# First attention on 64-row tiles of TensorE, with the side work of a tile dealt out anew

### What does this kernel compute?

```python
q = rotary(x @ Wq) * SCALE            # per head, 64 wide
kv = rotary(x @ Wkv)                  # keys and values are the same
lkv = layernorm(own window + window before) * ln_local
gkv = layernorm(segment sums of kv, weighted by softmax(kv @ Wproj)) * ln_global
sim = concat([q @ gkv.T (64 segments), q @ lkv.T (2 x 128 keys)])   # with masks
out = softmax(sim) @ concat([gkv, lkv])
x = layernorm(x + out @ Wout + bout)
```

### What was edited?

The rotation of the queries moves from the product into side work as for the keys: project 512 columns, multiply by cosine and sine on VectorE, add on GpSimd, then turn two pairs of heads at a time into rows 0 to 63 and 64 to 127. Queries and keys of a pair then stand once, one head in each half of the rows, and local and segment keys stand in one row, so a head's scores are one product of 320 columns on 64 rows. The segment part of the values is done by head, in 64-column halves. ScalarE copies a turned pair of pairs in one instruction instead of four. One turn of keys or queries stands in each step. VectorE's and GpSimd's side work is spread anew, segment sums come one step sooner, segment keys are copied at the end of the tile, the second half of the bias addition is done in the next tile, and the addition of epsilon moves from GpSimd into VectorE's variance.

```diff
-    qT = sb("qT", [P, 2, H0, P])
-    KT = sb("KT", [P, H0, RING * P])
-    KG = sb("KG", [P, H0, NSEG])
+    qT = sb("qT", [P, 2, PAIRS, P])
+    KT = sb("KT", [P, PAIRS, KROW])
...
+        def q(n, np_, half):
+            if half == 0:
+                pe.wait_ge(rot_products, 2 * n + 1)
+            else:
+                pe.wait_ge(e0_done, n + 1)
+            pe.matmul(ps_r[:, :], xT[:, np_, :], wq[:, half * 512:half * 512 + 512],
+                      start=True, stop=True).then_inc(q_ready, 1)
...
+        def query_turn(n, j):
+            pe.wait_ge(qr_done, 2 * n + j // 2 + 1)
+            for k in range(2):
+                h = 4 * j + 2 * k
+                mm = pe.transpose(ps_k[:, k * P:(k + 1) * P], qr[:, h:h + 2, :].rearrange("p h d -> p (h d)"),
+                                  ident[:, :])
+            mm.then_inc(turn_ready, 1)
+
+        def side_turn(t, p):
+
+            pe.wait_ge(turn_copied, 8 * t + p + TURNS)
+            if p in (0, 2, 3):
+                keys_turn(t, max(p, 1))
+            elif p in (1, 4):
+                query_turn(t, {1: 2, 4: 3}[p])
+            elif p == 7:
+                keys_turn(t + 1, 0)
+            else:
+                query_turn(t + 1, p - 5)
...
-        def scores(t, par, p, slots, w):
-            if p % 2 == 0:
-                pe.wait_ge(kt_copied, 16 * t + 4 + 2 * p)
-            pe.wait_ge(q_done, 4 * (t + 1))
-
+        def scores(t, par, p, w):
             if p >= 2 or not is_first(t):
                 pe.wait_ge(exp_done, PAIRS * t + p - 1)
             bank = ps_s[p % 2]
             for a in range(2):
-                h = 2 * p + a
                 pe.matmul(bank[:, a, 0:KEYS], identb[:, :], masks[:, bass.ds(w, 1), a, :].rearrange("p a k -> p (a k)"),
                           start=True, stop=False)
-                for k, slot in enumerate(slots):
-                    at = LOCAL[a] + k * P
-                    pe.matmul(bank[:, a, at:at + P], qT[:, par, h, :], KT[:, h, bass.ds(slot * P, P)],
-                              start=False, stop=False)
-
-        def seg_scores(t, par, p):
-            bank = ps_s[p % 2]
-            if p == 0:
-                pe.wait_ge(kg_copied, t + 1)
             for a in range(2):
-                h = 2 * p + a
-                mm = pe.matmul(bank[:, a, GLOB[a]:GLOB[a] + NSEG], qT[:, par, h, :], KG[:, h, :], start=False, stop=True)
+                rows = slice(DH * a, DH * a + DH)
+                at = (KLOC, 0)[a]
+                if a == 0 and p % 2 == 0:
+                    pe.wait_ge(turn_copied, 8 * t + {0: 3, 2: 4, 4: 6, 6: 8}[p])
+                if a == 0 and p == 0:
+                    pe.wait_ge(kg_copied, t + 1)
+                mm = pe.matmul(bank[:, a, 0:KEYS], qT[rows, par, p, :], KT[rows, p, at:at + KEYS],
+                               start=False, stop=True)
             mm.then_inc(scores_ready, 1)
...
-            pe.matmul(ps_o[:, at:at + P], gV[:, par, p, :], pT[:, 4 * P:5 * P], start=True, stop=False,
-                      skip_group_check=True)
+            for a in range(2):
+                pe.matmul(ps_o[DH * a:DH * a + DH, at:at + P], gV[:, par, p, a * DH:(a + 1) * DH], pT[:, 4 * P:5 * P],
+                          start=True, stop=False, skip_group_check=True)
...
                 for p in range(PAIRS):
-                    if p == 5:
-                        logit_turn(n)
-                    scores(t, par, p, slots, t % WIN)
-                    if p:
-                        seg_scores(t, par, p)
-                    if p == 1:
+                    scores(t, par, p, t % WIN)
+                    if p == 0:
+                        kv(n, np_, 0, i + par)
+                    elif p == 1:
                         kv(n, np_, 1)
-                    elif p == 2:
-                        q(n, np_, 1)
-                    elif p == 3:
-                        q(n, np_, 3)
-                    elif p == 6:
-                        pk_turn(n)
                     if p >= 2:
                         values(t, par, p - 2, i)
                     elif not is_first(t):
                         values(t - 1, np_, p - 2 + PAIRS, None)
-                    if p == 0 and not is_first(t):
-                        seg_turn(t)
+                    if p == 4:
+                        logit_turn(n)
+                    elif p == 5:
+                        pk_turn(n)
                     if p == 0 and is_first(t):
-                        keys_turn(t, 2)
+                        side_turn(t, 0)
                     elif p == 0:
-                        turn(t - 1, PAIRS - 1, (t, 2))
+                        turn(t - 1, PAIRS - 1, (t, 0))
                     else:
-                        turn(t, p - 1, {1: (t, 3), 6: (n, 0), 7: (n, 1)}.get(p))
+                        turn(t, p - 1, (t, p))
                     if p == 0:
-                        seg_scores(t, par, p)
-                    if p == 0:
-                        kv(n, np_, 0, i + par)
-                    elif p == 1:
                         q(n, np_, 0)
-                    elif p == 2:
-                        q(n, np_, 2)
-                    elif p == 3 and not is_first(t):
+                    elif p == 4:
+                        q(n, np_, 1)
+                    elif p == 5:
+                        seg_sums(n)
+                    elif p == 2 and not is_first(t):
                         out_proj(t - 1, np_)
-                    elif p == 6:
-                        seg_sums(n)
+                    elif p == 7:
+                        seg_turn(n)
...
+        def copy_turn(t, p, own, other):
+            act.wait_ge(turn_ready, 8 * t + p + TURNS + 1)
+            if p in (1, 4):
+                j = {1: 4, 4: 6}[p]
+                dst, scale = qT[:, own, j:j + 2, :], DH ** -0.5
+            elif p in (5, 6):
+                dst, scale = qT[:, other, 2 * p - 10:2 * p - 8, :], DH ** -0.5
+            elif p in (0, 2, 3):
+                j = 2 * max(p, 1)
+                dst, scale = KT[:, j:j + 2, KLOC + own * P:KLOC + own * P + P], 1.0
+            else:
+                dst, scale = KT[:, 0:2, KLOC + other * P:KLOC + other * P + P], 1.0
+            act.activation(dst, ps_k.rearrange("p (k t) -> p k t", k=2), ACT.Copy, scale=scale).then_inc(turn_copied, 1)
...
+        def add_query(n, half):
+            pool.wait_ge(q_products, 2 * n + half + 1)
+            if not is_first(n):
+                pool.wait_ge(turn_ready, 8 * n - 6 if half == 0 else 8 * n)
+            hs = heads(half)
+            pool.tensor_tensor(qr[:, hs, :], rcq[:, hs, :], rsq[:, hs, :], ALU.add).then_inc(qr_done, 1)
...
-                    if p == 1:
+                    norm(t, p)
+                    if p == 0:
                         add_halves(n, 0)
+                    elif p == 1:
+                        add_halves(n, 1)
+                        weigh(n)
+                    elif p == 2:
+                        add_query(n, 0)
                     elif p == 3:
+                        deviation(n)
+                    elif p == 4:
                         keep_values(t, par, 1)
-                    elif p == 4:
-                        deviation(n)
                     elif p == 5:
                         gain(n, 0)
-                    norm(t, p)
-                    if p == 1:
-                        add_halves(n, 1)
-                    elif p == 2:
-                        weigh(n)
-                    elif p == 5:
+                        add_query(n, 1)
+                    elif p == 6:
+                        seg_deviation(n)
                         gain(n, 1)
-                    elif p == 6:
+                    elif p == 7:
                         keep_values(n, 1 - par, 0)
-                    elif p == 7:
-                        seg_deviation(n)
...
+        def rotate_query(n, w, half):
+            dve.wait_ge(q_ready, 2 * n + half + 1)
+            if not is_first(n):
+                dve.wait_ge(qr_done, 2 * n)
+            hs = heads(half)
+            r = ps_r[:, :].rearrange("p (h d) -> p h d", h=8)
+            c = cosn[:, bass.ds(w, 1), :].to_broadcast([P, 8, DH])
+            h = DH // 2
+            s0 = sinn[:, bass.ds(w, 1), 0:h].to_broadcast([P, 8, h])
+            s1 = sinn[:, bass.ds(w, 1), h:DH].to_broadcast([P, 8, h])
+            dve.tensor_tensor(rcq[:, hs, :], r, c, ALU.mult)
+            dve.tensor_tensor(rsq[:, hs, 0:h], r[:, :, h:DH], s0, ALU.mult)
+            dve.tensor_tensor(rsq[:, hs, h:DH], r[:, :, 0:h], s1, ALU.mult).then_inc(q_products, 1)
...
-                    if p == 0 and not is_first(t):
-                        copy_segments(t, t % WIN)
-                    elif p == 4 and not is_first(t):
-                        residual(t - 1)
+                    maxima(t, p)
+                    if p == 0:
+                        rotate(n, w, 0)
+                    elif p == 1:
+                        rotate(n, w, 1)
+                    elif p == 2:
```

(207 more changed lines are left out.)

22 lines of the change are left out of this document (4 added, 18 removed).

### What does the profiler show before the change?

The page is one execution under the profiler, slowest core; times in us unless marked ns, Lnnn a source line. Parts: engine busy times, 40 slices in busy tenths (PEclk is TensorE's granted clock), DMA queues, the critical chain, the costliest instruction groups (busy, mean ns, idle before and its releaser), DMA issues. The chain is left out here.

```text
span 2486.4 us, 49941 instructions
## 1 busy us (share of the span) xinstructions
PE 2142.9 (86%) x15146; PEld 1446.4 (58%) x15146; DVE 1741.1 (70%) x4280; ACT 1272.5 (51%) x2668; POOL 1057.1 (43%) x1578
## 2 busy tenths in 40 slices
PE   3999999999999999999976559999999999996486
PEld 2777878778778788787753323333333333325354
DVE  3666766666666666676646668999998999935375
ACT  1555555555555555555531105676676676771143
POOL 3766666667666666676643311000000000004586
PEclk9999999999999999999976758999999999996599
DMA  4010110110101101111011141211211211003221
GB/s 131 25 47 24 45 46 23 46 41 27 46 23 46 46 23 46 37 31 46 23 61 51 67 69 30 30 19 25 29 19 22 33 19 19 1 1 128 68 62 42
DMA packets 102920, 100.43 MB, mean 40 GB/s; under 512 B 48309, under 2 KB 89144, under 8 KB 102176
## 3 DMA queue, kind: packets, MB, share of 16 engines
q1 hardware_dynamic: 98160, 87.60, 14.2%
q0 software_dynamic: 4656, 11.49, 1.5%
HBM read 48.53 MB, written 50.46 MB: 40 GB/s over the span
## 5 line engine op out<-in xcount | busy, mean ns | idle before, releaser
L1484 DVE TENSOR_REDUCE cmax<-ps_q 128x1 f32<-128x512 f32 x1024 | 640.1, 681 | 71.5 <-PE ps_q L1372 71.2
L1336 ACT ACTIVATE pT<-ps_t 128x1024 f32<-128x1024 f32 x512 | 495.9, 1023 | 291.1 <-PE ps_t L1389 291.1
L479 ACT ACTIVATE pr<-ps_s,nmax 128x320 f32<-128x320 f32 x512 | 265.1, 523 | 415.1 <-DVE nmax L768 414.2
L1372 PE MATMUL ps_q<-ka,qa 62*128 62x512 f32 x1024 | 396.7, 494 | 53.9 <-DMA ka<-parts_dram 26.8
L1372 PEld LDWEIGHTS ps_q<-ka,qa 62*128 62x128 f32 x1024 | 165.3, 191 | 390.5 <-DVE cmax L1484 329.0
L597 POOL TENSOR_SCALAR pr<-pr,prec 128x320 f32<-128x320 f32 x512 | 314.2, 625 | 0.0
L354 PE MATMUL ps_s<-KT,qT 128*128 (+1 forms) x2048 | 307.6, 276 | 0.0
L354 PEld LDWEIGHTS ps_s<-KT,qT 128*128 128x128 f32 x2048 | 282.9, 192 | 19.5 <-issue 13.0
L1304 POOL COPY vg<-v 128x36 f32<-128x36 f32 (+1 forms) x128 | 20.8, 218 | 624.0 <-PE ps_o L1400 623.7
L557 POOL TENSOR_TENSOR spare<-spare 128x1 f32<-128x1 f32 x321 | 104.9, 327 | 418.6 <-DVE prec L773 416.0
L1400 PE MATMUL ps_o<-pT,vg 128*32 128x512 f32 x2048 | 274.3, 608 | 0.5 <-ACT pT L1336 0.3
(11 more groups left out here) (245 smaller groups left out, 3405.2 us busy)
## 6 DMA issues: line engine op xcount, KB each, us to landing
rows_dram<-blank SPq DMA_DIRECT2D x32, 1032.0 KB, 5.6
gV<-gk_dram SPq DMA_DIRECT2D x66, 128.0 KB, 2.9
parts_dram<-part SPq DMA_DIRECT2D x16, 512.0 KB, 3.0
qa<-parts_dram SPq DMA_DIRECT2D x128, 64.0 KB
ka<-parts_dram SPq DMA_DIRECT2D x128, 64.0 KB
w<-in_w SPq DMA_DIRECT2D x2, 2048.0 KB, 10.3
xT<-in_xT SPq DMA_DIRECT2D x34, 64.0 KB, 4.7
b<-in_b SPq DMA_DIRECT2D x1, 2048.0 KB, 17.3
```

The lines of the kernel that those rows point to most:

```text
L479: e = act.activation(pr[:, p % 2, a * KEYS:(a + 1) * KEYS], ps_s[p % 2][:, a, 0:KEYS], ACT.Exp, bias=nmax[:, p % 2, a:a + 1], scale=1.0, a ...
L1336: act.activation(pT[:, step % 2, 2 * k:2 * k + 2, :], ps_t[k][:, :, :], ACT.Exp, scale=SCALE1).then_inc(t_exp, 1)
L1372: pe.matmul(ps_q[bank(s, (kind, c))][:, :], qa[r, hg, a // 2, k * P:(k + 1) * P], ka[r, hg, a // 2, h * 512:(h + 1) * 512], start=True, st ...
L1484: dve.tensor_reduce(cmax[:, a, k, h:h + 1], ps_q[bank(s, (kind, c))][:, :], AX.X, ALU.max, negate=True).then_inc(unit_read, 1)
```

### How long did it take before?

| | before |
|---|---|
| time, median of 3 | 2490.01 us (2489.42 to 2490.44) |
| the profiled execution | 2488.17 us, span 2486.4 us |
| TensorE matmul / weight load busy | 86% / 58% of the span |
| VectorE, ScalarE, GpSimd busy | 70%, 51%, 43% |
| first attention | 20 of 40 slices of 62.2 us, TensorE at nine tenths or more |
| score products, windows (line 354) | x2048, 276 ns each, busy 307.6 us |
| score products, segments (line 363) | x1024, 266 ns each |
| query projection (line 292) | x1056, 283 ns each |
| values, segments / windows (lines 391, 396) | one and four per pair; line 396 x2048, 286 ns each |

### What did the forecast say?

TensorE was taken to bound the first attention: about 30 us of work plus 2.5 us of waits made 32.5 us a tile, 5.5 saved, times 32 is 175 us. Forecast: 2315 us, 2265 to 2390 for 8 in 10.

### Did it help?

New time over old: 1.0094, so slower.

The changed kernel takes 2513.76 us (median of 4, 2509.7 to 2517.25) against 2490.23 us: ratio 1.0094, 95% interval 1.0077 to 1.0111. It is slower by 23.5 us. The whole loss lies in the first attention: its last residual addition starts at 1316.69 us of the span where it stood at 1291.36 us, and what follows takes 1195 us in both (2512.2 - 1316.7 and 2486.4 - 1291.4). A tile took 38.0 us before, one in four of them 39.5; now it takes 38.9 and 39.6 us in turn.

What follows compares the result with a forecast made beforehand.

Steps and rivals of the forecast that it cites:

- TensorE's work would fall from about 35.4 to about 30 us a tile.: First attention, TensorE: savings on scores (3.5 us), queries (0.9) and values (about 1) leave about 30 us a tile.
- The scores of a pair: First attention, TensorE: masks and score products of a pair fall from 1.55 to about 1.1 us, 3.5 us saved a tile.
- the masks: Part of a pair's scores on TensorE: each mask takes 0.13 us.
- the four products: Scores of a pair on TensorE: four 320-column instructions, row halves overlapping in part, take three times 0.29 us, 0.88.
- The values: First attention, TensorE: the segment part, 0.32 us a step, overlaps as the rest; about 1 us saved a tile.
- a query half: Query projection on TensorE: four instructions of about 0.47 us, 1.9 together, plus eight turns of about 0.12; 0.9 saved.
- GpSimd and VectorE would gain a little over 1 us a tile each.: First attention: two GpSimd additions of 512 and slightly more VectorE work, a little over 1 us of their 25 each.
- "I allow 2.5 us of waits, about as now.": First attention: TensorE's waits per tile, including first scores waiting for segment keys, put at 2.5 us; tile 32.5 us.
- The rival named for the slower side: First attention: row halves do not overlap, first scores wait behind copies and longer steps; 39.5 us a tile, 2535 us; slower 0.05.

### Why was the prediction wrong?

The forecast was 2315 us (2265 to 2390); 2513.76 us were measured, and the sign was wrong.

*TensorE's work would fall from about 35.4 to about 30 us a tile.* This held. The scores of a pair were forecast at 1.1 us and took 1.11 us, in part by luck: the masks took 0.37 us where 0.26 was counted, and the four products 0.74 us where 0.88 was. That the products are short because the two row halves overlap fits these numbers, but no run put both heads on one half to show it. The values fell from 0.91 to 0.80 us; a query half of two 512-column instructions takes 607.40 - 606.43 = 0.97 us, from its start to that of the next masks, as forecast. With two GpSimd pieces and two VectorE pieces moved behind the work that they had delayed (2364.61 us), TensorE is busy 355.1 of 400 us; eleven tiles take 378.9 us there, 34.5 us each, so that is 30.6 us a tile.

*GpSimd and VectorE would gain a little over 1 us a tile each.* For GpSimd this held: 25.0 to 26.2 us in one tile. VectorE went from 25.5 to 27.2 us, but not by more work: two of its instructions are 0.9 us longer each beside a GpSimd piece, and with the two GpSimd pieces moved to the last step it is busy for 25.3 us. That neither engine was full was no protection: the question was where the pieces stand.

*"I allow 2.5 us of waits, about as now."* This is the step that failed; with about 30 us of work on TensorE it made the 32.5 us a tile of the forecast. TensorE's idle time went from 26.9 to 72.0 us in 400 us, from 2.6 to 7.1 us a tile (at a mean of 38.3 and 39.3 us a tile), and the clock took more on top. It was written down as an allowance where each wait had to be followed through the lists of VectorE and GpSimd, step by step, in the new order. The diff shows this order: a query addition in front of a scaling, a gain product one step later, beside the segment keys, a residual that waits for the projection in front of a reciprocal. Even with these pieces moved the allowance was too small: TensorE is idle for 44.9 of 400 us then, about 3.9 us a tile.

**The main cause of the measured outcome** is this new order of the side work. Two GpSimd pieces, 1.27 us each, were put in steps 5 and 6, in front of and beside the chain of segment keys that the next tile's first scores now wait for; moved to the last step they gave back 92 us (2421.93 us). VectorE's wait for the output projection and its logit sum were put in front of a reciprocal; moved one step on they gave back 43 us (2470.66 us). Both moves together gave back 149 us, and the kernel took 2364.61 us, 5.2% less than before the change, with the same products on TensorE and the same work everywhere. In the kernel as changed TensorE's saving was spent waiting for these two chains.

*A part that the forecast lacked: the clock.* With TensorE idle for 3.1 us of the last 5.0 us of a tile, its granted clock fell in every tile, and the dense first step of the next one ran at a mean of 0.73 in one tile and 0.53 in the next; before, in steps where it was busy for 3.08 of 4.5 us at the same place, most tiles kept 1.00. Spare turns in the idle time, which do no useful work, brought the clock to 1.00 and the time from 2513.76 to 2452.70 us. The Trainium skill, "TensorE: Matmul & The Clock Gate", section "What's actually happening", says that the low rate is the default and that activity releases the engine from it; the traces agree, with a granted clock of 0.93 in 400 us of the changed kernel and of 1.00 with the spare turns. The 61 us that this gave back are not on top of the 149: shorter waits also keep the clock up (0.98 with both moves). And the clock alone is not the cause, since without the drop a tile still takes 37.4 us, against 38.0 us before and 33.8 us with both moves.

*The rival named for the slower side* was that row halves do not overlap and that each tile's first scores stand behind the copies and the longer steps of the two other engines, 39.5 us a tile and 2535 us. The second half was right: TensorE waits 2.05 us for the segment keys at the end of a tile. The first was not: four score products take 0.74 us where four in a row would take about 1.17. That its 39.5 us lie so near the measured 38.9 and 39.6 is luck, as the drop of the clock, which it did not name, is part of them.

What stays open: with both moves a tile without a drop of the clock takes 33.8 us where 32.5 us were forecast. TensorE still waits about 1.1 us for the segment keys and 0.9 us for the segment weights in each tile; giving the segment scores of the first pair their own place behind the values, as in the kernel before, was not tried.

### What carries over to other kernels?

When work is taken from the fullest engine, the time that comes back is set by the next chain it waits for: walk the other engines' lists in their order, one step at a time, and look for a piece that stands in front of what the full engine needs, or beside it on an engine that it can hold. An allowance for waits "as now" is not to be had when the order of those lists changes. If a matmul-bound stage begins to stand idle at the same place in every round, look at the granted clock of the stretch behind it before you believe the instruction times there.

### What did the runs show of the hardware that was not expected?

A VectorE instruction can be held for as long as a GpSimd instruction runs beside it. The first product of the segment keys (128x64) takes 0.31 us in the kernel before and 1.25 us beside a GpSimd product of two operands, with which it ends; the bias addition takes 0.69 us before and 1.64 us beside a GpSimd addition. Moving only the GpSimd piece brought each back to 0.31 and 0.68 us. Not every VectorE instruction is held: the sum over 128x256 elements at 632.59, beside a GpSimd product of the same form, took 0.61 us, against a mean of 0.60 us in the kernel before. The Trainium skill, "SBUF — State Buffer", section "SBUF: two separate sides", describes a pair of ports for which GpSimd and some VectorE instructions, among them those with two inputs in SBUF, compete, one locking the other out for a whole instruction; the traces agree, with 1.64 against 0.69 us for the bias addition, which has two such inputs.

Four score instructions of 320 columns, two on each half of the rows and issued half by half, took 0.74 us together, 0.19 us each, against an estimated 0.29 us for that many columns by the products on all rows (0.12 us for 128 columns).
